# Grey image: three scalings on ScalarE and two additions on GpSimd in place of one scaling on ScalarE and two fused operations on VectorE

**Profile.** One profiled execution on the slowest core, in us unless ns is written; L12 is line 12 of the kernel. 1 busy time (PEld: TensorE's weight loads), 2 busy tenths in 40 slices (PEclk: granted clock), 3 DMA queues, 4 the chain that ended last, 5 costly groups with the idle time before them and its releaser, 6 DMA issues. The chain is left out here.

```text
span 545.3 us, 9837 instructions
## 1 busy us (share of the span) xinstructions
PE 410.2 (75%) x3740; PEld 288.2 (53%) x3740; DVE 393.1 (72%) x724; ACT 242.6 (44%) x326; POOL 79.2 (15%) x127
## 2 busy tenths in 40 slices
PE   0356596789799699979979979996985845559655
PEld 0144254657577567757757756775754633323243
DVE  1289715857896988889699788868875274279995
ACT  1123072174357338435734733652463403139562
POOL 6000101010101102010111110201010010003326
PEclk9977589899899999989999998997998985669968
DMA  3986107046325605632560570413040040000004
GB/s 110 296 235 125 59 28 196 32 119 162 98 55 144 177 1 118 164 91 65 132 176 0 136 177 2 108 35 96 3 117 3 1 115 3 0 2 0 0 20 135
DMA packets 45089, 48.23 MB, mean 88 GB/s; under 512 B 5634, under 2 KB 38148, under 8 KB 45060
## 3 DMA queue, kind: packets, MB, share of 16 engines
q1 hardware_dynamic: 45060, 47.83, 34.1%
HBM read 18.03 MB, written 4.21 MB: 41 GB/s over the span
## 5 line engine op out<-in xcount | busy, mean ns | idle before, releaser
L687 DVE TENSOR_REDUCE negm<-score 128x4 f32<-128x1024 f32 x64 | 75.8, 1219 | 14.2 <-PE score L1083 13.8
L899 ACT ACTIVATE pt<-score 128x1024 f32<-128x1024 f32 x64 | 62.0, 1026 | 13.6 <-PE score L1113 12.9
L1083 PE MATMUL score<-ks,qs 96*128 96x256 bf16 x256 | 42.6, 310 | 30.4 <-DMA ks<-parts 23.5
L1048 PE MATMUL bank<-xt,wqkv 128*128 128x256 f32 x256 | 62.6, 394 | 1.6 <-ACT xt L870 1.6
L1048 PEld LDWEIGHTS bank<-xt,wqkv 128*128 128x128 f32 x256 | 47.8, 194 | 14.7 <-issue 7.7
L1083 PEld LDWEIGHTS score<-ks,qs 96*128 96x128 bf16 x256 | 24.4, 108 | 46.4 <-DMA ks<-parts 26.7
L517 POOL TENSOR_TENSOR hb<-h,bproj 128x512 f32<-128x512 f32 x16 | 20.3, 1270 | 190.5 <-DVE h L731 131.1
L1113 PE MATMUL score<-qs,ks 99*128 99x256 bf16 x256 | 36.7, 282 | 6.5 <-DMA qs<-mt 5.1
L882 ACT ACTIVATE qkf<-bank,bqk 128x256 f32<-128x256 f32 x64 | 26.7, 467 | 29.5 <-PE bank L1048 29.5
L1026 PE MATMUL heads_out<-columns,wconv 102*32 102x256 f32 x256 | 18.8, 443 | 26.8 <-DMA columns<-padded_gray 26.8
L904 ACT ACTIVATE kp<-kp,small 128x1024 f32<-128x1024 f32 x16 | 18.4, 1149 | 44.3 <-DVE kp L702 44.3
(11 more groups left out here) (162 smaller groups left out, 796.7 us busy)
## 6 DMA issues: line engine op xcount, KB each, us to landing
qks<-parts SPq DMA_DIRECT2D x48, 256.0 KB, 4.3
xin<-in_x SPq DMA_DIRECT2D x8, 768.0 KB, 5.1
columns<-padded_gray SPq DMA_DIRECT2D x24, 256.0 KB
qs<-parts SPq DMA_DIRECT2D x48, 128.0 KB, 2.4
ks<-parts SPq DMA_DIRECT2D x48, 128.0 KB, 2.5
padded_gray<-gpad SPq DMA_DIRECT2D x8, 258.0 KB, 2.5
out_h<-hall SPq DMA_DIRECT2D x8, 256.0 KB, 2.1
wqkv<-in_L_attn_w_qkv SPq DMA_DIRECT2D x1, 768.0 KB, 6.5
```

The lines of the kernel that those rows point to most:

```text
L687: v.tensor_reduce(negm[0][:, t, n:n + 4], score[g % 2][:, :, :].rearrange("p a (b s) -> p (a b) s", b=2), AX.X, ALU.max, negate=True).then ...
L899: a.activation(pt[:, g % 4].rearrange("p h t s -> p h (t s)"), score[g % 2][:, :, :], ACT.Exp).then_inc(exp_done, 1)
L1048: last = mm(dst[:, c * S:(c + 1) * S], wqkv[L][:, kc, col:col + P], xt[:, kc, :], start=(kc == 0), stop=(kc == KC - 1))
L1083: last = mm(dst[:, j // 2, (j % 2) * S:(j % 2 + 1) * S], qs0[0:STACK, n, t * P:(t + 1) * P], ks0[0:STACK, n, :], start=True, stop=True)
```

**Timings so far.**

| what | before |
|---|---|
| median of 3 runs | 549.86 us (549.41 to 551.86) |
| the profiled execution's own time | 547.12 us |
| its span in the profile | 545.3 us |
| PE busy | 410.2 us (75%) |
| DVE busy | 393.1 us (72%) |
| ACT busy | 242.6 us (44%) |
| POOL busy | 79.2 us (15%) |
| grey on ACT, line 856 | 8 operations, 632 ns each (median) |
| grey on DVE, lines 604 and 607 | 8 operations each, 692 ns each (median) |

**Computes.**

```python
_GRAY_W = (0.2989, 0.587, 0.114)
gray = jnp.einsum('bchw,c->bhw', x, w)[:, None]          # x: (8, 3, 256, 256) float32
edges = jax.lax.conv_general_dilated(gray, scharr, window_strides=(1, 1), padding='SAME', ...)
abs_edges = jnp.sqrt(jnp.square(edges))
h = abs_edges.sum(axis=1) / 2                            # tokens: (8, 256, 256)
h = h + attention_0(layernorm(h))                        # softmax attention, 16 heads
h = h + ternary_linear(layernorm(h))
h = h + attention_1(layernorm(h))                        # linear attention
h = h + quantised_gated_ffn(layernorm(h))
```

**Change tried.** ACT now scales all three planes in place in `xin`, each by its weight (three operations in place of one). The two sums are plain additions in place of fused multiply-adds; for the first image DVE does them, for the other seven POOL, at the end of its list for a step. The scratch tile `gray_r`, which shared the memory of `ao`, is gone.

```diff
--- before.py
+++ after.py
@@ -206,7 +206,6 @@
         den = sb("den", [P, T, NH])
         rec = [sb(f"rec{i}", [P, T, NH]) for i in range(2)]
         ao = sb("ao", [P, T, D])
-        gray_r = ao
         at = sb("at", [P, KC, S])
 
 
@@ -267,7 +266,7 @@
         clip_set = sem("clip_set")
         xmax_done = sem("xmax_done")
         x_in = sem("x_in")
-        gray_red_done = sem("gray_red_done")
+        gray_scaled = sem("gray_scaled")
         gray_done = sem("gray_done")
         padded_out = sem("padded_out")
         columns_in = sem("columns_in")
@@ -517,6 +516,14 @@
                 g.tensor_tensor(hb[L][:], h[2 * L][:], bproj[L][:].unsqueeze(1).to_broadcast([P, T, D]),
                                 ALU.add).then_inc(hb_done[L], 1)
 
+            def gray(b):
+
+                pool.wait_ge(gray_scaled, b * CH + CH)
+                g.tensor_tensor(xin[:, 0:2, :], xin[:, 0:2, :], xin[:, 2:4, :], ALU.add).then_inc(gray_done, 1)
+                pool.wait_ge(gray_done, b * 2 + 1)
+                pool.wait_ge(padded_out, b * 16)
+                g.tensor_tensor(gpad[:, :, 1:D + 1], xin[:, 0:2, :], xin[:, 4:6, :], ALU.add).then_inc(gray_done, 1)
+
             def ternary_mean():
 
                 pool.wait_ge(tern_sum, 1)
@@ -535,11 +542,13 @@
                     add_bias(i - 1, 1, h2_done)
                 if here[-2]:
                     rstd_of(i - 2, 3)
+                if here[2] and not first(i + 2):
+                    gray(i + 2)
                 if here[1]:
                     if first(i + 1):
                         ternary_mean()
 
-            run_steps(nc.gpsimd, step, 2, 1)
+            run_steps(nc.gpsimd, step, 2, 2)
 
 
         @block.vector
@@ -596,16 +605,11 @@
 
             def gray(b):
 
-                if first(b):
-                    dve.wait_ge(pad_zeros, 1)
-                if later(b):
-                    dve.wait_ge(padded_out, b * 16)
-                dve.wait_ge(gray_red_done, b + 1)
-                v.scalar_tensor_tensor(gray_r[:], xin[:, 2:4, :], GRAY[1], gray_r[:], ALU.mult,
-                                       ALU.add).then_inc(gray_done, 1)
-                dve.wait_ge(gray_done, b * 2 + 1)
-                v.scalar_tensor_tensor(gpad[:, :, 1:D + 1], xin[:, 4:6, :], GRAY[2], gray_r[:], ALU.mult,
-                                       ALU.add).then_inc(gray_done, 1)
+                dve.wait_ge(pad_zeros, 1)
+                dve.wait_ge(gray_scaled, CH)
+                v.tensor_tensor(xin[:, 0:2, :], xin[:, 0:2, :], xin[:, 2:4, :], ALU.add).then_inc(gray_done, 1)
+                dve.wait_ge(gray_done, 1)
+                v.tensor_tensor(gpad[:, :, 1:D + 1], xin[:, 0:2, :], xin[:, 4:6, :], ALU.add).then_inc(gray_done, 1)
 
             def tokens(b):
 
@@ -822,8 +826,8 @@
                     norm_apply(i - 2, 3)
                     largest(i - 2)
                 if here[2]:
-                    gray(i + 2)
                     if first(i + 2):
+                        gray(i + 2)
                         make_bands()
                         scale_key_bias()
                 if here[-1]:
@@ -849,11 +853,11 @@
         def _(act):
             a = nc.scalar
 
-            def gray_red(b):
+            def gray_scale(b):
                 act.wait_ge(x_in, b * 16 + 16)
-                if later(b):
-                    act.wait_ge(gray_done, b * 2)
-                a.activation(gray_r[:], xin[:, 0:2, :], ACT.Copy, scale=GRAY[0]).then_inc(gray_red_done, 1)
+                for c in range(CH):
+                    plane = xin[:, c * T:c * T + T, :]
+                    a.activation(plane, plane, ACT.Copy, scale=GRAY[c]).then_inc(gray_scaled, 1)
 
             def edge_maps(b):
                 if later(b):
@@ -945,7 +949,7 @@
                 if here[-1]:
                     softmax_exp(i - 1, range(0, 6))
                 if here[1]:
-                    gray_red(i + 1)
+                    gray_scale(i + 1)
                 if here[0]:
                     turned(i, 0)
                 if here[-1]:
```

**After the run.** New time over old: 1.0204, so slower.

The changed kernel takes 561.0 us (median of 4 runs, 560.29 to 562.17) against 549.63 us of the kernel before on the same chip (548.47 to 551.86): ratio 1.0204, 95% interval 1.0167 to 1.0241. That is 11.4 us more. The profiled executions lie 14.0 us apart (spans 545.3 and 559.3 us), because the profiled execution of before was, at 547.12 us, one of its fastest.

What follows compares the result with a forecast made beforehand. The prediction took a chain through ACT and TensorE to bound each step where the change acts. 549.86 + 3.0 (six steps) + 1.0 (start) = 553.9 us; it predicted 553.7 us, range 550.5 to 556.5.

Steps and rivals of the forecast that it cites:

- ACT delays the query product: Chain through ACT and TensorE: two more scalings cost about 1.04 us, 0.55 us hidden, about 0.5 us left; six steps, 3.0 us.
- The grey image comes some 2.3 us later: GpSimd's additions, about 1.27 us each, in otherwise idle time: grey image some 2.3 us later, still ahead of the stacking transfers.
- VectorE's relief buys nothing: VectorE loses two 0.69 us operations in seven steps, but the reduction behind already idles 1.67 us for TensorE: no gain.
- The start costs 1.0 us for the two scalings: At the start TensorE waits 18.14 us for the first columns; nothing hides the two scalings: 1.0 us more.
- The rival: At the start, second image's columns arrive several microseconds earlier, VectorE relieved: about 547.5 us; faster by over 0.5%: chance 0.09.

**Why the prediction was wrong.**

The prediction forecast the direction: slower, 553.7 us in a range of 550.5 to 556.5. Measured were 561.0 us against 549.6, so the loss is 11.4 us, nearly three times the 4 us forecast. The main cause of the measured outcome is that the grey image, finished by GpSimd 2.25 us later in each step (store issued 4.43 in place of 2.18 us behind the grey scaling), has its column read-back, three transfers of 256 KB for each image, still in the DMA engines when the second stream starts, twelve transfers of 128 KB with the stacked queries and keys that the next scores wait for. From the start of that stream to the scores it takes 10.81 us in place of 9.84, six times over, 5.8 us in all. With two thirds of the late columns' bytes left out, and the rest of the changed kernel as it was, it took 557.0 us in place of 561.0, and that stretch 9.84 us.

Point by point:

- **ACT delays the query product by about 0.5 us in each of six steps, 3.0 us: right, a little large.** The copy of the turned tokens to xt moved by 1.04 us, the product by 0.43 us and the stacking by 0.40 us; 2.4 us in all. Two extra ACT operations alone in the kernel before made it 0.4 to 4.1 us slower (95% interval).
- **The grey image comes some 2.3 us later, still ahead of the stacking transfers, and this costs nothing: the step that failed.** The 2.25 us were right. 1.0 us of them came with ACT's scalings, the rest with GpSimd. But "ahead" was true of the issues of the transfers only. The prediction did not ask when the bytes are through: the columns' lead over the stacking (from issue to issue) fell from 4.79 to 2.86 us, and the busy share of the DMA engines, 0.58 and 0.75 in the first and second 4 us of the stacking before, was 1.09 and 0.99. The keys' transfers then landed 3.6 us after issue in place of 2.5. With the store held back by 1.70 us alone, the kernel before took 556.3 us in place of 550.1 (4.2 to 7.5 us more, 95% interval), though its engines' own work for the images was the same.
- **Why a short overlap hurts to the end of the stream.** The stacking transfers are issued back to back, one every 0.6 us, 128 KB each, which is about 210 GB/s; after the change the engines moved 196 and 213 GB/s at full share. So what lies ahead at the start is worked off only slowly. In a step of the changed kernel the first stacking transfer landed 3.7 us after its issue, the eleventh 2.9 us and the last keys, the ones the scores wait for, 3.3 us; before, these three took 2.3, 2.5 and 2.4 us. A smaller remainder does go: with the store held back, in the two steps whose columns had 3.35 and 3.44 us of lead, the first transfer landed after 3.0 us and the last keys after 2.5 and 2.4 us, without loss. All the transfers here are issued by SP. The Trainium skill (DMA: Bandwidth & Descriptors, section "Queues, rings and completion order") states that SP's row of queues has one ring on each of the DMA engines, and that on each engine descriptors are consumed in ring order. The trace agrees as far as it goes: what is issued behind the late columns lands late (keys 3.6 us in place of 2.5), and with two thirds of the columns' bytes left out it lands after 2.4 us again; it does not show single rings.
- **The size could be estimated from the profile before.** Three transfers of 256 KB, at the 199 GB/s that the engines moved in the 4 us ahead of the stacking, take 3.95 us. The columns' lead was 4.79 us; with a grey image 2.3 us later and a stacking 0.5 us later, as forecast, 3.0 us are left. By this estimate about 1.0 us of the columns stands before the stacking; measured was a loss of 0.97 us per step.
- **VectorE's relief buys nothing: right.** VectorE's reduction behind the place where the grey operations stood idled 28.1 us in total in place of 13.6. With the additions put back on VectorE for all images, the kernel took 554.5 us, 6.5 us faster than the changed one: GpSimd's operation, nearly twice as long (1.27 us against 0.69), made the columns late enough to matter. With VectorE's additions the columns' lead was 4.14 us, and from the stacking to the scores it took 9.82 us.
- **The start costs 1.0 us for the two scalings: too small.** The first columns landed 0.8 us later, near the forecast. Missed was that GpSimd's additions for the second image run beside VectorE's first layer norm and stretch it from 0.73 to 2.69 us. In the traces, the grey scaling of image 2 starts at 75.0 to 77.3 us in four kernels with the start of before (mean 75.9), at 78.8 and 80.4 us in two with the changed start (mean 79.6), and at 77.7 and 78.5 us in two where the second image was added on VectorE (mean 78.1). That makes some 3.7 us for the start, about 1.5 of it from the second image's additions; the spread within the groups is 0.8 to 2.3 us, and the whole time of the changed kernel with only this image's additions moved to VectorE (560.7 us in place of 561.0) does not resolve it. What the rest of the start's loss comes from stays open.
- **The rival, that the second image's earlier columns let the start end sooner: it did not happen.** Its store was issued at 30.50 us in place of 34.26, but the column reads at 36.59 in place of 36.78: the store, issued right behind loads of weights, landed after 6.1 us in place of 2.5 us.

Together: 2.4 (ACT) + 5.8 (late columns) + some 3.7 (start) = 11.9 us, against 11.4 us measured. The first two terms rest on runs that isolate them, though the sizes of all three are read from the timelines; the third is the least certain. With the columns' bytes left out, the medians of the whole time gave back 4.0 us of the 5.8.

**What to carry to other kernels.**

When work moves to a slower engine that "has nothing to do", follow its result to the transfers behind it: it is the time when their bytes are through, not when they are issued, that must lie ahead of the next stream which the path waits for. A stream that keeps the DMA engines busy has little room to work off what lies ahead of it; here the loss of a step rose as the columns' lead shrank, in the means from none at 4.1 us or more, over 0.5 us at 3.3 us and 0.7 us at 3.0 us, to 1.0 us at 2.9 us. To see this beforehand, cut the trace into windows at the start of the stream and read the DMA share on both sides.

**What was not expected of the hardware.**

Two VectorE operations (a subtraction and multiplication by columns, 128 x 256 float32 each, from SBUF to SBUF) took 2.69 us together in place of 0.73 us while GpSimd ran two additions of 1.26 us, and each ended just after one of these. With the additions elsewhere they took 0.74 us again. The Trainium skill (SBUF — State Buffer, section "Who interferes with whom") states that VectorE and GpSimd share a pair of SBUF ports which one instruction holds to its end while the other waits, and that a `tensor_scalar`, as these two are, can be one that needs them. The trace agrees: the first began 0.06 us after GpSimd's addition (26.71 and 26.65 us) and the longer of the two lasted 1.42 us.
